# Value products of two heads interleaved on two column ranges of TensorE, row sums inverted in a small tile, batches unrolled

### What does this kernel compute?

```python
q = (x @ wq).reshape(Bq, Tq, N_KV, N_REP, HEAD_DIM)
k_lat = (x @ wk_down).reshape(Bq, Tq, N_KV, D_LAT)
v_lat = (x @ wv_down).reshape(Bq, Tq, N_KV, D_LAT)
k = jnp.einsum('bkhl,ld->bkhd', k_lat, wk_up)
v = jnp.einsum('bkhl,ld->bkhd', v_lat, wv_up)
scores = jnp.einsum('bqhrd,bkhd->bhrqk', q, k) * scale
scores = jnp.where(causal, scores, jnp.finfo(scores.dtype).min)
probs = jax.nn.softmax(scores, axis=-1)
y = jnp.einsum('bhrqk,bkhd->bqhrd', probs, v)
return y.reshape(Bq, Tq, N_HEADS * HEAD_DIM) @ wo
```

### What does the change do?

The value products of heads 2h and 2h+1 are issued alternately, one on the first 64 columns of TensorE and one on the last 64. There are three prob tiles instead of two in attention a. One ScalarE copy of 128 x 512 takes both heads out of PSUM, and DMAs put each head's y into its place in yT and one row of its sums, as 8 x 64, into the tile sums. VectorE inverts the sums of four heads as 32 x 64; a DMA writes them to DRAM, another reads them back, spread over 32 partitions for each head, and VectorE multiplies. ORDER of attention a is another. In both attentions the loop over the middle batches is unrolled. The scratch for dynamic DMA is set to 8192.

```diff
+            PROBS = 3 if A else 2
+            PVS = H // 2 if A else H
...
-                y_sum, yT = T("y_sum", [P, YC, SEQ]), T("yT", [P, YC, SEQ])
+                yT = T("yT", [P, YC, SEQ])
+                if A:
+                    y_pair, y_rec = T("y_pair", [P, SEQ]), T("y_rec", [P, SEQ])
+                    sums = T("sums", [H * SUM_ROWS, SEQ // SUM_ROWS])
+                else:
+                    y_sum = T("y_sum", [P, YC, SEQ])
...
-                    ORDER = (("stats", 0), ("norm", 0), ("scale", 1), ("prep", 0), ("exp", 0), ("prep", 1),
-                             ("exp", 1), ("prep", 2), ("prep", 3), ("stack", 0), ("fin", 0), ("pv", 0), ("v", 0),
-                             ("stats", 1), ("exp", 2), ("norm", 1), ("pv", 1), ("r_norm", 0), ("exp", 3), ("max", 0),
-                             ("pv", 2), ("route", 0), ("exp", 4), ("route", 1), ("max", 1), ("choose", 0),
-                             ("max", 2), ("pv", 3), ("choose", 1), ("exp", 5), ("pv", 4), ("max", 3), ("pv", 5),
-                             ("exp", 6), ("exp", 7), ("route", 2), ("scatter", 0), ("max", 4), ("scale", 0),
-                             ("max", 5), ("pv", 6), ("scatter", 1), ("max", 6), ("max", 7), ("pv", 7),
-                             ("scatter", 2), ("scatter", 3), ("max_t", 0), ("free", 0))
+                    ORDER = (("stats", 0), ("norm", 0), ("prep", 0), ("exp", 0), ("recip", 1), ("prep", 1), ("exp", 1),
+                             ("prep", 2), ("prep", 3), ("stack", 0), ("spread", 1), ("pv", 0), ("v", 0), ("scale", 1),
+                             ("exp", 2), ("fin", 0), ("stats", 1), ("exp", 3), ("norm", 1), ("max", 0), ("r_norm", 0),
+                             ("pv", 1), ("exp", 4), ("route", 0), ("max", 1), ("exp", 5), ("route", 1), ("max", 2),
+                             ("choose", 0), ("pv", 2), ("max", 3), ("choose", 1), ("exp", 6), ("recip", 0), ("max", 4),
+                             ("exp", 7), ("route", 2), ("spread", 0), ("scatter", 0), ("max", 5), ("pv", 3),
+                             ("scatter", 1), ("max", 6), ("scale", 0), ("scatter", 2), ("max", 7), ("scatter", 3),
+                             ("max_t", 0), ("free", 0))
...
-                    body(eng, -1, FIRST, 1, 0)
-                    body(eng, 0, START, 0, 1)
-                    with eng.Fori(0, (BATCH - 4) // 2) as i:
-                        for u in (1, 2):
-                            body(eng, i * 2 + u, MID, u % 2, (u + 1) % 2)
-                    for b, part in ((BATCH - 3, MID), (BATCH - 2, LATE), (BATCH - 1, END), (BATCH, AFTER)):
-                        body(eng, b, part, b % 2, (b + 1) % 2)
+                    parts = {-1: FIRST, 0: START, BATCH - 2: LATE, BATCH - 1: END, BATCH: AFTER}
+                    for b in range(-1, BATCH + 1):
+                        body(eng, b, parts.get(b, MID), b % 2, (b + 1) % 2)
...
-                            slot = b * H + h
-                            pe.wait_ge(masked, slot + 1)
+                            slot = b * PVS + h
+                            heads = (2 * h, 2 * h + 1) if A else (h,)
+                            pe.wait_ge(masked, b * H + heads[-1] + 1)
                             if h == 0 and part <= LATE:
 
                                 pe.wait_ge(m_free, free + at[("prep", PREP - 1 if PREP % 2 else PREP - 2)][1] + 1)
                             if h == 0:
                                 pe.wait_ge(v_ready, b + 1)
-                            wait(pe, y_free, slot - 1 if A else slot)
-                            y0 = (h % 2) * YM if A else 0
+                            wait(pe, y_free, slot)
                             for kt in range(TPB):
-                                mm = pe.matmul(ps_y[y0:y0 + YM, kt * P:SEQ], v[:, pb, kt * G + g, :],
-                                               prob[:, h % 2, P_START[kt]:P_START[kt] + (TPB - kt) * P],
-                                               start=(kt == 0), stop=(kt == TPB - 1), skip_group_check=True)
+                                for j, hh in enumerate(heads):
+                                    mm = pe.matmul(ps_y[j * YM:(j + 1) * YM, kt * P:SEQ], v[:, pb, kt * G + hh * G // H, :],
+                                                   prob[:, (b * H + hh) % PROBS, P_START[kt]:P_START[kt] + (TPB - kt) * P],
+                                                   start=(kt == 0), stop=(kt == TPB - 1), skip_group_check=True)
                             mm.then_inc(y_full, 1)
...
-                                    wait(act, y_full, slot - 1)
+                                    wait(act, y_full, (slot - PROBS) // 2 + 1 if A else slot - 1)
                                 act.wait_ge(st_full, 3 * slot + i + 1)
-                                act.activation(prob[:, h % 2, i * 512:i * 512 + cols], ps_st[i][:, 0:cols],
+                                act.activation(prob[:, slot % PROBS, i * 512:i * 512 + cols], ps_st[i][:, 0:cols],
                                                ACT.Exp).then_inc(st_free, 1)
+                        elif what == "pv" and A:
+                            slot = b * PVS + h
+                            wait(act, y_moved, 64 * slot)
+                            act.wait_ge(y_full, slot + 1)
+                            act.copy(y_pair[:], ps_y[:]).then_inc(y_free, 1)
                         elif what == "pv":
                             slot = b * H + h
-                            y0, o0 = ((h % 2) * YM, (h % 4) * DV) if A else (0, h * DV)
+                            o0 = h * DV
                             if h == 0 and part in (MID, LATE, END):
                                 act.wait_ge(m_full, full + at[("fin", 0)][0] + 1)
                             act.wait_ge(y_full, slot + 1)
-                            act.copy(yT[o0:o0 + DV, h // 4, :], ps_y[y0:y0 + DV, :])
-                            act.copy(y_sum[o0:o0 + DV, h // 4, :], ps_y[y0 + DV:y0 + YM, :]).then_inc(y_free, 1)
+                            act.copy(yT[o0:o0 + DV, h // 4, :], ps_y[0:DV, :])
+                            act.copy(y_sum[o0:o0 + DV, h // 4, :], ps_y[DV:YM, :]).then_inc(y_free, 1)
...
+                        elif what == "recip":
+                            m = b if h == 0 else r
+                            dve.wait_ge(y_moved, 64 * (PVS * m + 2 * h + 2))
+                            half = sums[h * 4 * SUM_ROWS:(h + 1) * 4 * SUM_ROWS, :]
+                            dve.reciprocal(half, half).then_inc(recip, 1)
+                        elif what == "scale" and A:
+                            m = b if h == 0 else r
+                            dve.wait_ge(rec_in, 16 * (YC * m + h + 1))
+                            dve.tensor_tensor(yT[:, h, :], yT[:, h, :], y_rec[:], ALU.mult).then_inc(y_ready, 1)
                         elif what == "scale":
...
+                        elif what == "pv" and A:
+
+                            if h == 0 and part in (MID, LATE, END):
+                                sp.wait_ge(m_full, full + at[("fin", 0)][0] + 1)
+                                sp.sem_inc(load_turn, 1)
+                            sp.wait_ge(y_free, b * PVS + h + 1)
+                            for j in range(2):
+                                hh = 2 * h + j
+                                sp.dma_start(yT[hh % 4 * DV:(hh % 4 + 1) * DV, hh // 4, :], y_pair[j * YM:j * YM + DV, :])\
+                                  .then_inc(y_moved, 16)
+                                sp.dma_start(sums[hh * SUM_ROWS:(hh + 1) * SUM_ROWS, :],
+                                             y_pair[j * YM + DV:j * YM + DV + 1, :].rearrange("p (a n) -> p a n", a=SUM_ROWS))\
+                                  .then_inc(y_moved, 16)
+                        elif what == "spread":
+                            m = b if h == 0 else b - 1
+                            sp.wait_ge(recip, YC * m + h + 1)
+                            half = slice(h * 4 * SUM_ROWS, (h + 1) * 4 * SUM_ROWS)
+                            sp.dma_start(sum_rows[4 * h:4 * h + 4, :].rearrange("h (a n) -> (h a) n", a=SUM_ROWS), sums[half, :])\
+                              .then_inc(sums_out, 16)
+                            sp.wait_ge(sums_out, 16 * (YC * m + h + 1))
+                            sp.sem_inc(load_turn, 1)
+                            wait(sp, y_ready, YC * m + h)
+                            sp.dma_start(y_rec[:], sum_rows[4 * h:4 * h + 4, :].unsqueeze(1).to_broadcast([4, DV, SEQ]))\
+                              .then_inc(rec_in, 16)
...
-    nc = bacc.Bacc("TRN2", target_bir_lowering=False, num_devices=1)
+    nc = bacc.Bacc("TRN2", target_bir_lowering=False, num_devices=1, dynamic_dma_scratch_size=8192)
```

More of the change, by code:

```diff
@@ L49 @@
 BANK_COLS = [512, 512, 256]
+SUM_ROWS = 8
 def make_constants():
@@ L140, in build @@
         by_token = nc.dram_tensor("by_token", (2 * TOKENS, D), F32, kind="Internal").ap()
+        sum_rows = nc.dram_tensor("sum_rows", (HA, SEQ), F32, kind="Internal").ap()
         def load():
@@ L281, in attention @@
```

(20 more changed lines are left out.)

### What did one profiled run look like?

One profiled execution on the slowest core, in us unless ns is written; L12 is line 12 of the kernel. 1 busy time (PEld: TensorE's weight loads), 2 busy tenths in 40 slices (PEclk: granted clock), 3 DMA queues, 4 the chain that ended last, 5 costly groups with the idle time before them and its releaser, 6 DMA issues. The chain is left out here.

```text
span 1442.2 us, 22910 instructions
## 1 busy us (share of the span) xinstructions
PE 1109.5 (77%) x5344; PEld 785.9 (54%) x5345; DVE 852.2 (59%) x2553; ACT 490.8 (34%) x1081; POOL 424.6 (29%) x532
## 2 busy tenths in 40 slices
PE   2798887888978834999996388787778329999990
PEld 1455454554545523888885245454445218888880
DVE  3546656666565463666664646666766536666654
ACT  0154343443434412555553022211122105555540
POOL 1122324233243132333332112443334322333330
PEclk9588888997888966999998567766677659999995
DMA  4222131221212001111110422112222011111116
GB/s 114 70 70 52 41 78 37 60 72 39 70 47 55 7 20 47 43 44 40 44 42 19 112 57 57 40 53 73 74 59 57 19 39 41 43 43 43 44 28 175
DMA packets 82268, 78.08 MB, mean 54 GB/s; under 512 B 15151, under 2 KB 59962, under 8 KB 82200
## 3 DMA queue, kind: packets, MB, share of 16 engines
q1 hardware_dynamic: 69272, 58.36, 16.0%
q0 software_dynamic: 8704, 16.87, 3.5%
q10 hardware_dynamic: 4224, 2.10, 0.5%
HBM read 28.70 MB, written 21.18 MB: 35 GB/s over the span
## 5 line engine op out<-in xcount | busy, mean ns | idle before, releaser
L1095 POOL DMA_INDIRECT by_token<-sb_y_out,sb_to_row x144 | 141.4, 982 | 328.6 <-DVE sb_y_out L1087 299.5
L526 PE MATMUL ps_ya<-sb_prob_a,sb_v_a 128*64 128x512 f32 (+3 forms) x512 | 171.1, 483 | 1.2 <-POOL sb_prob_a L779 0.9
L1044 PE MATMUL ps_ey<-sb_w_down,sb_h_hi 128*128 x576 | 143.8, 282 | 2.9 <-DVE sb_y_out L1087 2.9
L1045 PE MATMUL ps_ey<-sb_w_down,sb_h_lo 128*128 x576 | 143.9, 282 | 0.0
L1072 DVE TENSOR_TENSOR sb_h_lo<-ps_eh,sb_h_hi 128x512 fp32r<-128x512 f32 x144 | 99.5, 691 | 47.9 <-ACT sb_h_hi L1055 47.9
L526 PEld LDWEIGHTS ps_ya<-sb_prob_a,sb_v_a 128*64 128x64 f32 x512 | 70.6, 149 | 93.6 <-issue 77.2
L1078 DVE SCALAR_TENSOR_TENSOR sb_h<-ps_eg,sb_up 128x512 f32<-128x512 f32 x144 | 99.6, 691 | 24.7 <-PE ps_eg L1036 7.9
L1044 PEld LDWEIGHTS ps_ey<-sb_w_down,sb_h_hi 128*128 128x128 f32 x576 | 108.7, 189 | 9.3 <-issue 3.6
L596 ACT COPY sb_yT_a<-ps_ya 32x512 f32<-32x512 f32 x64 | 36.9, 576 | 221.7 <-PE ps_ya L526 221.7
L1045 PEld LDWEIGHTS ps_ey<-sb_w_down,sb_h_lo 128*128 128x128 f32 x576 | 108.9, 189 | 6.0
L779 POOL TENSOR_SCALAR_AFFINE_SELECT sb_prob_a<-sb_prob_a 128x256 f32<-128x256 f32 x128 | 49.6, 412 | 201.9 <-ACT sb_prob_a L588 201.8
(11 more groups left out here) (309 smaller groups left out, 2549.3 us busy)
## 6 DMA issues: line engine op xcount, KB each, us to landing
sb_xg<-gathered SPq DMA_DIRECT2D x144, 64.5 KB, 1.8
sb_q_stack_a<-sb_q_hi_a SPq DMA_DIRECT2D x128, 64.0 KB, 2.0
sb_w_raw_a<-in_w_ffn SPq DMA_DIRECT2D x24, 256.0 KB, 2.7
sb_q_stack_a<-sb_q_lo_a SPq DMA_DIRECT2D x64, 64.0 KB, 2.0
sb_parts_b<-by_token SPq DMA_DIRECT2D x16, 256.0 KB, 3.2
sb_q_stack_b<-sb_q_hi_b SPq DMA_DIRECT2D x32, 128.0 KB, 2.3
sb_q_stack_b<-sb_q_lo_b SPq DMA_DIRECT2D x32, 128.0 KB, 2.4
sb_parts_out<-by_token SPq DMA_DIRECT2D x16, 256.0 KB, 5.0
```

The costliest lines, as they stand in the source:

```text
L526: mm = pe.matmul(ps_y[y0:y0 + YM, kt * P:SEQ], v[:, pb, kt * G + g, :], prob[:, h % 2, P_START[kt]:P_START[kt] + (TPB - kt) * P], start=(k ...
L1044: pe.matmul(ps_y[:, 0:2 * D], h_hi[:, k, cols], w_down[:, w_d], start=(c == 0), stop=False)
L1045: mm = pe.matmul(ps_y[:, 0:2 * D], h_lo[:, k, cols], w_down[:, w_d], start=False, stop=(c == FC - 1))
L1095: pool.indirect_dma_start(by_token, bass.IndirectOffsetOnAxis(ap=to_row[:, k:k + 1], axis=0), y[:, k, :], None, bounds_check=2 * TOKENS - ...
```

### How long did it take before?

| | |
|---|---|
| time, median of 3 (lowest to highest) | 1439.91 us (1438.8 to 1444.18) |
| span of the profiled execution | 1442.2 us |
| first attention, value products start at / last start at | 76.2 us / 510.9 us |
| TensorE busy, whole span | 1109.5 us (77%) |
| VectorE busy | 852.2 us (59%) |
| ScalarE busy | 490.8 us (34%) |
| GpSimd busy | 424.6 us (29%) |

### Did it help?

New time over old: 1.0956, so slower.

The changed kernel takes 1582.49 us (1581.2 to 1583.79, 3 runs) against 1439.91 us (1438.8 to 1444.18). It is slower by 142.6 us. The quotient of the two medians is 1.0990; the estimate of the ratio is 1.0956, with a 95% interval of 1.0897 to 1.1015.

What follows compares the result with a forecast made beforehand. The prediction took TensorE to bound most of the first attention. From 1440 us it took off 68 for paired value products and added 20 for the output projection's waits: 1392 us, between 1362 and 1428.

Steps and rivals of the forecast that it cites:

- TensorE bounds the stage before: First attention, roughly 35 to 515 us: TensorE busiest, 44.64 and 42.28 us of two 50 us stretches.
- products on different column ranges run side by side: First attention's value products, each on 64 of 128 columns: two on different columns overlap, as seen in the weight preparation.
- The factor, 0.6 of the serial time: First attention's value products, 171.1 us of TensorE: pairs need about 0.6 of the serial time.
- the estimate of 68: First attention's value products: pairing takes 0.4 x 171.1 = 68 us off TensorE.
- 54 us of reciprocals on VectorE: First attention: two reciprocals of 3.346 us per batch leave VectorE, 54 us in all, but VectorE is not the bound.
- unrolling counts as nothing: Unrolled loops over the middle batches: counted as no change in time.
- the wait of the output projection: First attention: the sums' three transfers, about 2.0 us each, delay it 2 to 3 us per batch, about 20 us.
- The way to a slower kernel: First attention: gaps hold TensorE at half clock for most of each batch, ending near 1470 us; chance of slower 0.07.

### Why was the prediction wrong?

The forecast was 1392 us, range 1362 to 1428; measured were 1582.49 us. The main cause of the slower kernel: the first attention's order of steps put new transfers into SyncE's queue behind 30 stacking transfers that take this queue 19.0 us per batch. With the sums' write-out and read-back moved ahead of the stacking, and nothing else, the time fell from 1582.49 to 1483.64 us; with the transfers that empty the pair's tile issued by ScalarE from its own queue as well, to 1402.43 us (this one is called the mended kernel from here on). The two moves give back 180.1 us, more than the 142.6 us that were lost; the kernel before took 1443.81 us (13 runs) beside them.

Point by point:

- That TensorE bounds the stage before was right: it was busy 374.9 of the 434.7 us between the first and the last start of the value products. Putting the two heads' products one after the other again in the mended kernel added 54.7 us of TensorE's time and raised the kernel's from 1402.43 to 1443.33 us.
- That products on different column ranges run side by side was right. The factor, 0.6 of the serial time, came out as 0.62 (106.5 against 171.1 us busy; 64.6 us saved, for the estimate of 68), but with some luck, since two errors cancel. At full clock 16 paired instructions last 2.38 us in the changed kernel, as long as 8 did before (2.37 us). The Trainium skill, TensorE: Matmul & The Clock Gate, "Part 3: Packing small matmuls — row/col tiling", says that small matmuls in different column groups of the array run concurrently; this case's trace agrees, with 16 in the time of 8. At an equal clock the factor is thus 0.5; the measured 0.62 holds the lower clock of the changed kernel, 0.72 against 0.87 in the stage. At that clock TensorE's other work there took 16.7 us longer too, so that its busy time in the stage fell by 47.9 us and not by 68.
- That 54 us of reciprocals on VectorE would bring nothing of note is borne out, though not tried alone: they went from 3.34 us to 0.54 us each, and the mended kernel without interleaving takes 1443.33 us against 1443.81 us for the kernel before. That equality is a balance: between the first and the last value product it is 11.1 us longer than the kernel before, and elsewhere 9.5 us shorter.
- That unrolling counts as nothing is in accord with the second attention, where the value products span 279.3 us against 277.2 us; alone it was not tried. The mended kernel gained 11.2 us outside the first attention's value products, which the sum has nowhere; their cause stays open.
- The step that failed is the wait of the output projection, put at 2 to 3 us per batch, about 20 us in all. It was recognised that the transfers stand "in SyncE's order behind the stacking transfers", but they were priced by their landing, about 2.0 us each, and not by the time that the queue needs to issue what stands ahead. The wait measured 23.94 us at one batch boundary and 156.4 us in all. The landing was priced too low as well: VectorE could start only 5.4 us after the issue of the read-back. The issue time was in the trace of before, where the stacking of one batch went out from 249.44 to 268.4 us (first and last line of SyncE's queue):

```profile
249.44 1.20 SPq L868 DMA_DIRECT2D sb_k_stack_a<-sb_k_hi_a  x2
...
267.79 0.59 SPq L875 DMA_DIRECT2D sb_q_stack_a<-sb_q_hi_a  x1
```

It cost next to nothing there (TensorE waited 1.6 us in the whole stage for a stacked q), as each head's scores need, besides the stacked k, only the three transfers of that head, and nothing that VectorE or the output projection waited for in those 19 us stood behind them.

- A second wait was not in the sum at all: one tile holds a pair's result until SyncE has emptied it, so ScalarE's next copy also depends on that queue. In the changed kernel it hid behind the first; with the sums' trip moved ahead it showed 119.0 us of ScalarE's idle time, and having ScalarE issue these transfers gave 81.2 us.
- The way to a slower kernel, gaps that hold TensorE at half clock, happened in part: the mean granted clock of the stage was 0.72, before 0.87. But it is not the main loss, which is idle time: TensorE's rose from 59.8 to 247.0 us in the stage. The clock rose again as the waits went, to 0.74 with the sums' trip moved ahead and 0.79 in the mended kernel.

So one term of the sum was put at 20 us where the trace has 156.4 us, and a wait behind it was left out. With both mended the kernel takes 1402.43 us, 10 us from the 1392 us, but this nearness is partly luck: in the stage the sum had 68 - 20 = 48 us of gain and the mended kernel has 33.1 (TensorE busy 58.8 us less, idle 25.7 us more), and 11.2 us came from outside it.

### What carries over to other kernels?

When a change puts a transfer into the path of a computing engine, read the issuing queue's own timeline: what stands ahead of it times the issue time of each, here 30 x 0.63 us, was 19.0 of the 26.25 us that VectorE waited, and the landing time of about 2 us says nothing of it. A tile that only a DMA can empty ties the engine that fills it to that queue, too, and such waits hide behind each other: removing the first gave 98.9 us, the second another 81.2. A queue of another engine was cheap here, as ScalarE had the time: 16 issues per batch of 0.5 to 0.7 us, 9.6 us in all, on an engine that was busy 122 of the stage's 402 us. TensorE's waits for the exponentials rose by 5.5 us with it, from 8.7 to 14.2.

### What did the runs show of the hardware?

A DMA of 2 KB costs the issuing queue as much as one of 64 KB: the sums of one head take 0.67 us to issue and its y 0.51 us; the read-back of 256 KB takes 0.60 us and a 256 KB load of weights 0.36 us. The size of these transfers does not set their issue time. Nor does their shape alone: the write-out of the inverted sums, the same transfer each time, took 0.34 us to issue when the queue had been idle (275.92 us in the changed kernel) and 0.58 us right behind the 30 stacking transfers (320.39 us). What sets it was not tried. The Trainium skill, DMA: Bandwidth & Descriptors, "Issuing engines are not separate DMA queues", says that issuing from several engines only saves the sequencer's time, which is usually small relative to the DMA; here one issue took 0.63 us against about 2.0 us until the transfer had landed, but 30 in a row took 19.0 us. Taking the pairs' transfers from behind them, to ScalarE's queue, was worth 81.2 us of the kernel.

Products on two column ranges of TensorE ran fully side by side only when issued by turns: at full clock, sixteen instructions of 64 columns took 2.37 to 2.38 us by turns, 3.90 us as eight and eight, and eight alone took 2.37 us.

VectorE's reciprocal went with the elements per partition more than with all elements: the 128 x 512 tile took 3.34 us and the 32 x 64 tile 0.54 us, a sixth, where its columns are an eighth and its elements a thirty-second.
